# A hybrid layer on one core: three sets of expert rows and slots, and result rows ordered by partition and then chunk

## The diff under test

The router's row buffers, slot buffers and scatter semaphores become three, picked by the pair's number modulo 3. This holds in both routed stages. To find the room, `in_cos` of the space stage moves into a part of a buffer of the first stage that is no longer used. Result rows of a choice are ordered by partition and then chunk (row p * 16 + c) in place of chunk and then partition (row c * 128 + p), so a load of k chunks reads k * 512 bytes in one piece for each partition, and neighbouring tokens' rows are 8 KB apart.

```diff
@@ constants
-        "ids": (np.arange(2)[None, None, None, :] * B * T + np.arange(NCHUNK).reshape(1, NPAIR, 2, 1) * P
-                + p[:, None, None, None]).reshape(P, NPAIR * 4),
+        "ids": (np.arange(2)[None, None, None, :] * B * T + np.arange(NCHUNK).reshape(1, NPAIR, 2, 1)
+                + p[:, None, None, None] * NCHUNK).reshape(P, NPAIR * 4),
@@ class Route                        (SETS = 3)
-        self.rows = [sb(f"rows{i}", 2, 2, ROW) for i in range(2)]
+        self.rows = [sb(f"rows{i}", 2, 2, ROW) for i in range(SETS)]
...
-        self.slots = [sb(f"slots{i}", 4, dt=U32) for i in range(2)]
+        self.slots = [sb(f"slots{i}", 4, dt=U32) for i in range(SETS)]
...
-    def scattered(self, par):
-        return (self.s.scattered0, self.s.scattered1)[par]
+    def scattered(self, n):
+        return self.s.scattered[n.k % SETS]
+
+    def wait_rows_free(self, eng, n):
+        wait(eng, self.scattered(n), n.k // SETS * 64)
...
@@ def scalar_normed(self, act, n):   (vector_normed in the same way)
-        wait(act, self.scattered(n.par), n.k_half * 64)
+        self.wait_rows_free(act, n)
         for u in range(2):
-            nc.scalar.activation(self.rows[n.par][:, u, :, 0:D],
+            nc.scalar.activation(self.rows[n.k % SETS][:, u, :, 0:D],
...
@@ def gpsimd_scatter(self, pool, n, rows_out):
-                    self.rows[n.par][:, u, k, :], None).then_inc(self.scattered(n.par), 16)
+                    self.rows[n.k % SETS][:, u, k, :], None).then_inc(self.scattered(n), 16)
...
@@ def load_results(eng, m, rows, choice, chunks, arrived):
-    at = choice * B * T + chunks.start * P
+    of_choice = rows[choice * B * T:(choice + 1) * B * T, :].rearrange("(p c) d -> p c d", c=NCHUNK)
     eng.dma_start(m.results[:, choice, chunks.start:chunks.stop, :],
-              rows[at:at + len(chunks) * P, :].rearrange("(c p) d -> p c d", p=P)).then_inc(arrived, 16)
+                  of_choice[:, chunks.start:chunks.stop, :]).then_inc(arrived, 16)
@@ def space_and_route(ctx, nc, m, dram, late, r, ex):
-    in_cos = sb("in_cos", B, 2, C)
...
+    in_cos = free[6].rearrange("s (b u t) -> s b u t", b=B, u=2)
```

More of the change, by code:

```diff
@@ L46 @@
 SU_WEIGHTS = 4
+SETS = 3
 TABLE_STEPS = 1 + 2 * LEVELS + 1
@@ L476, in __init__ @@
             semaphores(ctx, nc, prefix, "rank_ps place moved picked slot_f slots")
-        self.s.scattered0, self.s.scattered1, self.s.plan = \
-            semaphores(ctx, nc, prefix, "scattered0 scattered1 plan")
+        self.s.scattered = semaphores(ctx, nc, prefix, "scattered0 scattered1 scattered2")
+        (self.s.plan,) = semaphores(ctx, nc, prefix, "plan")
         self.s.marks, self.s.rstd_log, self.s.shift = semaphores(ctx, nc, prefix, "marks rstd_log shift")
@@ L550, in vector_normed @@
         wait(dve, self.s.rstd, n.k + 1)
-        wait(dve, self.scattered(n.par), n.k_half * 64)
+        self.wait_rows_free(dve, n)
         for u in range(2):
-            self.nc.vector.tensor_scalar(self.rows[n.par][:, u, :, 0:D],
+            self.nc.vector.tensor_scalar(self.rows[n.k % SETS][:, u, :, 0:D],
                                          chunk_rows(self.m, n, u).unsqueeze(1).to_broadcast([P, 2, D]),
@@ L556, in vector_normed @@
         ids = self.m.c["ids"][:, bass.ds(n.n * 4, 4)].rearrange("p (u k) -> p u k", u=2)
-        self.nc.vector.tensor_copy(self.rows[n.par][:, :, :, D], ids).then_inc(self.s.xn, 1)
+        self.nc.vector.tensor_copy(self.rows[n.k % SETS][:, :, :, D], ids).then_inc(self.s.xn, 1)
     def x_bank(self, n):
@@ L576, in scalar_normed @@
         ids = self.m.c["ids"][:, bass.ds(n.n * 4, 4)].rearrange("p (u k) -> p u k", u=2)
-        nc.scalar.copy(self.rows[n.par][:, :, :, D], ids).then_inc(s.xn, 1)
+        nc.scalar.copy(self.rows[n.k % SETS][:, :, :, D], ids).then_inc(s.xn, 1)
     def tensor_transposed(self, pe, n):
@@ L583, in tensor_transposed @@
         for u in range(2):
-            mm = pe.transpose(to[:, P * u:P * u + P], self.rows[n.par][:, u, 0, 0:D], m.c["ident"])
+            mm = pe.transpose(to[:, P * u:P * u + P], self.rows[n.k % SETS][:, u, 0, 0:D], m.c["ident"])
         mm.then_inc(s.x_t_ps, 1)
@@ L690, in gate @@
     def gate(self, n, k):
-        return self.rows[n.par][:, :, k, D + 1]
+        return self.rows[n.k % SETS][:, :, k, D + 1]
     def gate_first(self, dve, n):
@@ L732, in slots_out @@
         wait(dve, self.s.slot_f, n.k + 1)
-        self.nc.vector.tensor_copy(self.slots[n.par][:], self.slot_f[:]).then_inc(self.s.slots, 1)
+        self.nc.vector.tensor_copy(self.slots[n.k % SETS][:], self.slot_f[:]).then_inc(self.s.slots, 1)
     def gpsimd_scatter(self, pool, n, rows_out):
@@ L739, in gpsimd_scatter @@
                 self.nc.gpsimd.indirect_dma_start(
-                    rows_out[:, :], bass.IndirectOffsetOnAxis(ap=self.slots[n.par][:, 2 * u + k:2 * u + k + 1], axis=0),
-                    self.rows[n.par][:, u, k, :], None).then_inc(self.scattered(n.par), 16)
+                    rows_out[:, :], bass.IndirectOffsetOnAxis(ap=self.slots[n.k % SETS][:, 2 * u + k:2 * u + k + 1], axis=0),
+                    self.rows[n.k % SETS][:, u, k, :], None).then_inc(self.scattered(n), 16)
     def rows_there(self, eng, last):
-        for par in range(2):
-            eng.wait_ge(self.scattered(par), 64 * (last.k + 1) // 2)
+        for j, scattered in enumerate(self.s.scattered):
+            eng.wait_ge(scattered, 64 * len(range(j, last.k + 1, SETS)))
         eng.wait_ge(self.s.tails_out, 16 * E * (last.k + 1) // NPAIR)
```

## The program it belongs to

```python
x = x + attn_a(layernorm(x))   # gated slot attention, 4 heads, 64 slots
x = x + ffn(layernorm(x))      # 8 experts of width 512
x = x + attn_b(layernorm(x))   # diagonal state space, 64 complex states, scan over T
x = x + ffn(layernorm(x))

# ffn: each token goes to the two experts with the highest router logits
logits = x @ router_w + router_b
scores, idx = top_k(logits, 2)
gates = softmax(scores)
out = sum over the two of gate * (relu(x @ W1[e] + b1[e]) @ W2[e] + b2[e])
```

## The kernel as it stood

| | |
|---|---|
| median of 3 runs | 510.06 us (507.22 to 510.45) |
| profiled execution, own time | 509.09 us |
| its span | 507.2 us |
| mean granted TensorE clock | 0.839 |
| PE, DVE, ACT, POOL busy | 388.7, 353.2, 247.9, 181.5 us |
| ScalarE before L573, idle until a scatter landed, 318 to 400 us | 17.2 us in 6 waits |
| GpSimd before L739, idle until the slots of L733, 318 to 400 us | 68.6 us in 7 waits |

### Its profile

The page is one execution under the profiler, slowest core; times in us unless marked ns, Lnnn a source line. Parts: engine busy times, 40 slices in busy tenths (PEclk is TensorE's granted clock), DMA queues, the critical chain, the costliest instruction groups (busy, mean ns, idle before and its releaser), DMA issues.

```text
span 507.2 us, 12680 instructions
## 1 busy us (share of the span) xinstructions
PE 388.7 (77%) x3381; PEld 335.9 (66%) x3381; DVE 353.2 (70%) x1509; ACT 247.9 (49%) x696; POOL 181.5 (36%) x235
## 2 busy tenths in 40 slices
PE   0499899999999975189999937768763259999950
PEld 0287677787877854179999934556553249999940
DVE  3437888888888845648988945866653628889844
ACT  1447375484573722146777714544422037777720
POOL 4699400330311306305545530034443505455440
PEclk9979999999999977569999985765555569999985
DMA  7970000000000001212222223000100212222218
GB/s 162 292 173 2 1 1 2 22 23 2 24 12 13 22 1 37 68 50 63 74 63 73 62 82 110 2 22 21 33 27 28 78 39 70 63 77 68 68 38 241
DMA packets 41050, 29.30 MB, mean 58 GB/s; under 512 B 5936, under 2 KB 37456, under 8 KB 41008
## 3 DMA queue, kind: packets, MB, share of 16 engines
q1 hardware_dynamic: 30336, 16.66, 12.7%
q0 software_dynamic: 4544, 9.38, 5.5%
q10 hardware_dynamic: 6128, 2.76, 2.0%
HBM read 16.23 MB, written 12.55 MB: 57 GB/s over the span
## 4 chain that ended last, share of the span: by engine, by line
PE 62%; DVE 9%; issue 9%; DMA 8%; ACT 6%; POOL 4%; DVEq 0%; ACTq 0%; SPq 0%; POOLq 0%
PE banks L1587 14%; PE banks L1597 13%; POOL expert_inputs L739 4%; DMA expert_inputs<-ro_rows,ro_slots 4%; PE banks L977 3%; PE banks L893 3%; PE banks L969 2%; PE banks L1010 2%; PE banks L1020 2%; PE banks L1579 2%; PE banks L430 2%; DMA x_rows<-in_L_attn_a_x_dram 2%; DMA results<-expert_results 2%; PE banks L1000 2%; PE banks L929 2%
## 5 line engine op out<-in xcount | busy, mean ns | idle before, releaser
L739 POOL DMA_INDIRECT expert_inputs<-ro_rows,ro_slots x64 | 62.4, 976 | 200.4 <-DVE ro_slots L733 185.4
L1566 POOL DMA_INDIRECT expert_results<-ex_y,ex_to x78 | 75.5, 968 | 96.8 <-DVE ex_y L1643 85.9
L1587 PE MATMUL banks<-ex_x_t,ex_w_of_tile 128*128 128x128 f32 x624 | 86.3, 283 | 1.4 <-ACT ex_x_t L1674 1.4
L1597 PE MATMUL banks<-ex_w_of_tile,ex_h 128*128 128x128 f32 x624 | 83.5, 277 | 0.9 <-DVE ex_h L1624 0.9
L1587 PEld LDWEIGHTS banks<-ex_x_t,ex_w_of_tile 128*128 128x128 f32 x624 | 79.2, 199 | 2.8 <-ACT ex_x_t L1674 2.8
L1597 PEld LDWEIGHTS banks<-ex_w_of_tile,ex_h 128*128 128x128 f32 x624 | 76.7, 194 | 1.3 <-issue 1.2
L1678 ACT COPY ex_w_of_tile<-w 128x512 f32 x78 | 48.2, 619 | 15.5 <-DVE plan L788 15.5
L1624 DVE TENSOR_SCALAR ex_h<-banks,b 128x128 f32<-128x128 f32 x156 | 46.8, 340 | 8.0 <-PE banks L1587 7.7
L1686 ACT ACTIVATE ex_h<-banks,b 128x128 f32<-128x128 f32 x156 | 48.4, 361 | 2.3 <-PE banks L1587 2.3
L1674 ACT COPY ex_x_t<-banks 128x128 f32<-128x128 f32 x78 | 20.8, 266 | 53.5 <-PE banks L1579 53.5
L1579 PE MATMUL banks<-const,ex_x_in 128*128 128x128 f32 x78 | 22.1, 283 | 23.7 <-issue 12.7
(11 more groups left out here) (260 smaller groups left out, 860.4 us busy)
## 6 DMA issues: line engine op xcount, KB each, us to landing
ex_x_in<-expert_inputs SPq DMA_DIRECT2D x78, 65.0 KB
w<-in_L_ffn_W_dram SPq DMA_DIRECT2D x1, 2048.0 KB, 9.2
w<-in_L_ffn_W_dram SPq DMA_DIRECT2D x8, 256.0 KB, 7.2
results<-expert_results SPq DMA_DIRECT2D x6, 256.0 KB, 4.1
expert_results<-ex_y,ex_to POOLq DMA_INDIRECT x78
expert_inputs<-zero_rows SPq DMA_DIRECT2D x2, 520.0 KB, 8.8
expert_inputs<-ro_rows,ro_slots POOLq DMA_INDIRECT x64, 2.3
results<-expert_results SPq DMA_DIRECT2D x2, 512.0 KB, 5.8
```

Source lines behind the costliest of these rows:

```text
L739: self.nc.gpsimd.indirect_dma_start(rows_out[:, :], bass.IndirectOffsetOnAxis(ap=self.slots[n.par][:, 2 * u + k:2 * u + k + 1], axis=0), s ...
L1566: nc.gpsimd.indirect_dma_start(rows_out[:, :], bass.IndirectOffsetOnAxis(ap=to[j][:], axis=0), y[j][:], None).then_inc(stored[j], 16)
L1587: mm = pe.matmul(h_ps[j % 2][f // 2][:, P * (f % 2):P * (f % 2) + P], w1[j % GROUP][:, P * f:P * f + P], x_t[j % 2][:], start=True, stop=True)
L1597: mm = pe.matmul(y_ps[j % 2][:, 0:D], h[j % 2][:, f, :], w2[j][:, D * f:D * f + D], start=(f == 0), stop=(f == FB - 1))
```

## Expected

The space stage was taken as bound by the router's scatter loop, and with three sets by the body. From 510.1 us, 13.9 (5.8 + 8.1) there and 1 at the end were taken off: 495.0 us, range 488.5 to 501 us.

## On the chip

New time over old: 0.964, so faster.

The changed kernel takes 490.71 us (median of 4, 489.55 to 492.22) against 509.06 us of before on the same chip: ratio 0.964, 95% interval 0.960 to 0.969. The profiled execution took 492.22 us, its span is 490.2 us (507.2 before), its mean granted clock 0.868 (0.839).

What follows compares the result with a forecast made beforehand.

Steps and rivals of the forecast that it cites:

- One scatter follows another: Space stage: each pair's scatter waits for the one before through rows, transposes and ranks, 10.68 us from 342.83 to 353.51.
- The closing of the loop: Space stage: scatter landing frees ScalarE's row write; TensorE transposes those rows before the ranks that give the next scatter's slots.
- ScalarE's wait for a scatter's landing: Space stage: ScalarE waited 17.2 us; with three sets its rows wait for a scatter three pairs earlier, already landed.
- What is left is the body: Space stage: 8.76 us for three of six waiting bodies, saving 5.8 us; 8.0 for the last three, saving 8.1.
- The estimate of 8.0 us for the last three: Space stage: the last three bodies lack later pairs' sums and norms, so 8.0 us each, saving 8.1 us.
- The doubt that the prediction named: TensorE's clock in the space stage: over 0.50 puts the body below 8.8 us; half clock holds it near 9.
- Longer pieces of result rows: Kernel end: loads in 2 KB pieces for 512-byte ones arrive earlier and bring about 1 us, as an estimate.
- The row order could slow stores and loads: Expert tiles and both stages' ends: rows 8 KB apart cost over 14 us; slower by over 1% had chance 0.02.
- The 516 us named for this case: Whole kernel: time if result rows 8 KB apart slow stores and loads by more than 14 us.
- The eight scatters at the end stay: End of the space stage: the eight last scatters remain and only start earlier.
- The sum: Whole kernel: 510.1 us less 13.9 for the space stage and 1 for the loads at the end, 495 us.

## Afterwards

### Why the prediction was right in its direction, and short in its size

The main cause of the gain is that, with a third set of rows and slots, one pair's scatter no longer waits for the landing of the one before it. With the third set alone the space stage, in which the router's scatters of eight pairs run behind the state space's work, took 89.1 us, against 107.7 before and 90.4 with the whole change; the kernel took 0.971 times the time before (0.964 to 0.979). With the row order alone the stage took 107.2 us and the kernel 1.002 times the time before (0.999 to 1.005).

- *One scatter follows another, 10.68 us apart, as TensorE has the transposes of the next pair's rows ahead of the ranks.* The period held: from one pair's first scatter to the next pair's it was 10.77 us in the mean of six before, and 7.82 after. The closing of the loop was only half told. ScalarE's exp of one pair's margins, behind which that pair's slots come, also stood behind its write of the next pair's rows. With TensorE's order opened and two sets kept, the scatters still stood 10.3 us apart, in an execution of 513.9 us; with only ScalarE's exp of the margins moved ahead of its row write, 10.8; with both moved, 9.4 us and the kernel 0.989 times the time before (0.980 to 0.997). In the trace before, VectorE was done with the gates and then waited 0.41 us for TensorE's ranks (in the body that ends at 364.7 us), so the chain showed TensorE's path alone. The Trainium skill, PSUM — Partial Sum Buffer, Engine vs sequencer instructions, has ScalarE's and VectorE's queues as strict first-in-first-out and TensorE's products in program order; the four spacings agree, for each move brought its instruction out from behind a wait that was not its own.
- *With three sets ScalarE's wait for a scatter's landing is gone.* Right: 17.2 us of ScalarE's waits for scatters became none.
- *What is left is the body, 8.76 us for three and 8.0 us for three, so 13.9 us are gained.* A body is the loop's work for one pair. Its 8.76 us is the term that was mis-sized. The six spacings lost 64.6 - 46.9 = 17.7 us, the space stage 17.3. The first three spacings went from 32.8 to 23.2 us, a gain of 9.6 in place of 5.8; the last three from 31.8 to 23.7, a gain of 8.1, as forecast. The estimate of 8.0 us for the last three held in the mean of 7.9 alone, with some luck, for the three were 7.9, 6.3 and 9.5. The 8.76 us was one body, at a granted clock of 0.61, and bodies are not alike: after the change bodies 2 to 6 took 8.6, 7.3, 9.0, 6.9 and 8.0 us, at 0.60, 0.76, 0.62, 0.98 and 0.59; the last of them has less work on VectorE (5.8 us in place of 6.8 to 6.9). The doubt that the prediction named, that denser work may be granted more than 0.50, came out on the good side: from 311 us to the last end-of-body add the mean granted clock was 0.57 before and 0.73 after. That the clock has a share was shown with one unread product more per body on TensorE: in an execution of 486.3 us the clock was a granted 1.00 and the full bodies took 6.9 us; two of that kernel's four executions stayed at 491 to 494 us. It is not the whole of it: in the kernel with the third set alone a body at 0.59 took 7.4 us and the next at 0.62 took 8.8. How much of the missed 3.8 us is clock and how much the choice of one long body was not taken apart, and stays open.
- *Longer pieces of result rows bring about 1 us at the end.* They brought nothing that was measured: 14.4 us from the last loads' issue to the end before, 15.0 after, and 14.7 and 14.8 us in the kernels with the row order alone and with the third set alone. The loads ran at 344 GB/s with 512-byte pieces and at 358 with 2 KB, and the first sum could start 3.8 us after their issue before and 4.0 us after the change. Beside three sets the order's worth is not resolved: 494.3 us without it and 490.7 with it, with intervals that overlap.
- *The row order could slow stores and loads.* It did not: the second experts took 81.7 us before and 81.6 after. The 516 us named for this case was not worked out; the 495 forecast and the 14 us named make 509.
- *The eight scatters at the end stay.* Right: TensorE's wait ahead of the second experts was 12.7 us before and 13.3 after.

The sum was 14.9 us, the medians moved by 18.4: 3.8 more from the loop, 1 less from the loads, and the rest, under 1 us, within the spread of the executions. The forecast of 495.0 us was 4.3 us high; 1.0 us of that comes from the median before, which is 509.1 here and was 510.1 in the sum.

### What to carry to other kernels

Where a buffer's reuse waits for a DMA's landing, follow every in-order queue that stands behind that wait. If work of the pair before is queued behind it on two engines, moving one of them brings little (10.3 and 10.8 us against 10.8), moving both brings more (9.4 us), and a third buffer takes the wait out of both at once (7.8 us). Take the length of what is left from several bodies and at the clock that it will run at, not from the one body that happened not to wait.

### What the runs showed of the hardware

- More products can shorten a stage: one of 256 columns per body on TensorE, filled into its waits, came with a granted clock of 1.00 in bodies 2 to 6 in place of 0.59 to 0.98 and took the space stage from 90.4 to 85.3 us in the profiled execution; in two of four executions the kernel stayed at 491 to 494 us.
- Result rows 8 KB apart in device memory, written by indirect DMA and read in pieces of 2 KB, cost and brought nothing that can be measured against rows 512 bytes apart: the kernel took 1.002 times the time before (0.999 to 1.005) with this order alone.
- Four products of 128x128 took 1.22 us at the lower clock level and 0.71 us at the upper one, in neighbouring bodies of one execution.
